# Cross-attention scores on four 32-row strips of the array, keys masked four ways, and the order of all engines planned anew

### What is the reference?

```python
q = (x @ wq + bq).reshape(B, Sq, H, D).transpose(0, 2, 1, 3)
k = (y @ wk + bk).reshape(B, -1, H, D).transpose(0, 2, 1, 3)
scores = jnp.einsum('bhqd,bhkd->bhqk', q, k) / jnp.sqrt(jnp.asarray(D, x.dtype))
attn = jax.nn.softmax(scores, axis=-1)
...
x = x + jnp.tanh(g_xattn[0]) * _L0_xattn_ref(_layernorm(x, axis=-1), ctx_768, ...)
x = x + jnp.tanh(g_ffn[0]) * _L0_ffn_ref(_layernorm(x, axis=-1), ...)
x = x + jnp.tanh(g_xattn[1]) * _L1_xattn_ref(_layernorm(x, axis=-1), ctx_768, ...)
x = x + jnp.tanh(g_ffn[1]) * _L1_ffn_ref(_layernorm(x, axis=-1), ...)
```

### What does the change do?

- A score step of the cross-attention now multiplies 32 rows of the queries (four heads of width 8) with the same 32 rows of the keys. The four steps of a unit lie in four row strips of the array and go out one behind the other, into four banks.
- Heads lie in their natural order. `KM` holds four masked copies of the keys instead of 16, with the factor of the scores in the mask; one operation per layer makes it instead of four.
- There are six `XS` buffers instead of three.
- In the feed-forward, the six nodes' maxima stand in 16 rows of the contraction instead of 8, so that one copy could serve all heads. `HALVES` holds every unit, so two copies stay. The paths for `SCALED`, `X_BY_ACT` and `TOGETHER` are added with empty lists and aren't taken.
- The cost table, the copies given to VectorE (`BY_DVE`), `TURNS`, `LIFT` and the seed are new, and with them the order of all engines.

```diff
-KROWS = MROW + 2 * GM
+KROWS = MROW + 2 * 8
...
+SCALED = []
+X_BY_ACT = []
+HALVES = list(UNITS)
...
-NXS, NMP, NXQ = 3, 3, 2
+NXS, NMP, NXQ = 6, 3, 2
...
+def pe_rows():
+
+    return 'PE', 0.21, 0.85
...
-                work['s', kind, c, t, g] = [pe(1240), dve(308, 308), act(308)]
+                work['s', kind, c, t, g] = [pe_rows(), dve(308), act(77, True, 4)] if (c, t, g) in X_BY_ACT else [pe_rows(), ('DVE', .90, .96), ('ACT', .37, .46)]
...
-                if s_[0:2] == ('s', 'X') and s_[4] and (s_[0:4] + (s_[4] - 1,), 0) not in ends:
+                if engine == 'PE' and rows_open and s_ != rows_open or s_[0:2] == ('s', 'X') and s_[4] and s_ != rows_open:
                     at = 1e9
...
+                    size -= 3 if name == 'xs' and s_[4] == 0 else 0
...
-                    at = max(at, min(0.0 if b is None else ends[b] + HOP if b in ends else 1e9 for b in bank_free))
+                    at = max(at, sorted(0.0 if b is None else ends[b] + HOP if b in ends else 1e9 for b in bank_free)[3 if s_[0:2] == ('s', 'X') and s_[4] == 0 else 0])
...
-        KM = sb("km", [P, 16, SK])
+        KM = sb("km", [P, 4, SK])
...
-                    W('masked', ('km', c, g))
-                    pe.matmul(bank[:, 0:4 * SK], XQT[nth['xq', c, t] % NXQ][:], KM[:, 4 * g:4 * g + 4, :].rearrange("p h t -> p (h t)"), start=True, stop=True).then_inc(sems[written(s_)], 1)
+                    W('masked', ('km', c))
+                    rows = slice(32 * g, 32 * g + 32)
+                    pe.matmul(bank[:, 0:4 * SK], XQT[nth['xq', c, t] % NXQ][rows, :], KM[rows, :, :].rearrange("p h t -> p (h t)"), start=True, stop=True).then_inc(sems[written(s_)], 1)
...
-                    dve.tensor_tensor(KM[:, 4 * g:4 * g + 4, :], KXS[:].unsqueeze(1).broadcast_to([P, 4, SK]), MASK[:, 4 * g:4 * g + 4].unsqueeze(2).broadcast_to([P, 4, SK]),
+                    dve.tensor_tensor(KM[:, :, :], KXS[:].unsqueeze(1).broadcast_to([P, 4, SK]), MASK.unsqueeze(2).broadcast_to([P, 4, SK]),
...
-    sel_f = np.zeros((8, 8, SQ), np.uint16)
+    sel_f = np.zeros((16, 8, SQ), np.uint16)
     for part in range(2):
-        for r in range(4):
-            sel_f[4 * part + r, r::4, :] = one
+        for h in range(8):
+            sel_f[8 * part + h, h, :] = one
+    scale = f(DH['X']) ** f(-0.5)
+    mask = np.where(np.arange(P)[:, None] % 32 // DH['X'] == np.arange(4), scale, f(0)).astype(f)
```

More of the change, by code:

```diff
@@ L44, with biases, max_of, groups @@
 KEYS_BY_DMA = (0, 2)
-BY_DVE = [('ctxT', 'F', 0, 1), ('ctxT', 'F', 2, 0), ('ctxT', 'F', 2, 3), ('ctxT', 'F', 5, 0), ('ctxT', 'X', 0, 0), ('ctxT', 'X', 0, 1),
[5 rows of a table removed]
+BY_DVE = [
[5 rows of a table added]
+]
 FAST = [(1, 1), (2, 0), (3, 0), (4, 0), (5, 0)]
 KEYS = [('X', 0, -1)] + TILE_KEYS + [('F', c, -1) for c in range(1, NN)] + [('X', 1, -1)]
-EDGES_USED = [(k, c) for k in ('prep', 'prepb') for c in range(NN)]
+ALONE = tuple(range(NN))
+TOGETHER = [c for c in range(NN) if c not in ALONE]
+EDGES_USED = [('prep', c) for c in range(NN)] + [('prepb', c) for c in ALONE] + [('prepB',)] * bool(TOGETHER)
+def biases(c):
+    return ('prepb', c) if c in ALONE else ('prepT',)
+SCALED = []
+X_BY_ACT = []
+HALVES = list(UNITS)
+def max_of(c, t, g):
+    return g if (c, t) in HALVES else 0
+def groups(c, t):
+    return range(2 if (c, t) in HALVES else 1)
+def max_heads(c, t, g):
+    return (GM * g, GM) if (c, t) in HALVES else (0, 2 * GM)
 def query_step(kind, c, t):
@@ L88 @@
 SWITCH = 0.097
-TILED = ('pv', 'prepb')
+TILED = ('pv', 'prepb', 'prepB')
 HALF = ('mT', 'qx', 'kx')
 TO_FP32 = 0.08
-NXS, NMP, NXQ = 3, 3, 2
+NXS, NMP, NXQ = 6, 3, 2
 def pvb(kind, c):
@@ L138, in pe, with act @@
     return 'PE', cycles / 2400.0, cycles / 2400.0 + 0.17
-def act(n, bias=False):
-    extra = 0.09 if bias else 0.0
-    return 'ACT', 0.00083 * n + 0.07 + extra, 0.00083 * n + 0.17 + extra
+def pe_rows():
+    return 'PE', 0.21, 0.85
+def act(n, bias=False, times=1):
+    each = 0.00081 * n + 0.07 + (0.07 if bias else 0.0)
+    return 'ACT', times * each, times * each + 0.10
 def dve(*ops):
@@ L155, in by, with spread_by @@
     return dve(n) if step in BY_DVE else act(n, bias)
+def spread_by(step, n):
+    return ('DVE', 0.00058 * n + 0.16, 0.00058 * n + 0.24) if step in BY_DVE else ('ACT', 0.00098 * n + 0.11, 0.00098 * n + 0.21)
 def pool(*ops):
@@ L164 @@
 DMA_FROM = 8.6
+COLD = 10.3
 def dma(busy, us):
@@ L183, in attention @@
                 work['s', kind, c, t, h] = [pe(518 if c else 540), dve(512)]
+            for g in groups(c, t):
+                n = max_heads(c, t, g)[1]
+                work['mp', kind, c, t, g], work['mT', kind, c, t, g] = [dve(0, 0) if c else dve(4 * n, 0, 0)], [pe(134), spread_by(('mT', kind, c, t, g), P * n)]
             for g in range(2):
-                work['mp', kind, c, t, g], work['mT', kind, c, t, g] = [dve(0, 0) if c else dve(16, 0, 0)], [pe(134), by(('mT', kind, c, t), 512)]
                 for kt in range(4):
@@ L189, in attention @@
             work['pv', kind, c, t, j] = [pe(60 + 520 * pvb(kind, c))]
-        work['otc', kind, c, t], work['otT', kind, c, t] = [by(('otc', kind, c, t), 256)], [pe(516), dve(16, 128)]
+        work['otc', kind, c, t], work['otT', kind, c, t] = [by(('otc', kind, c, t), 256)], [pe(516), ('DVE', .49, .53) if kind == 'X' else ('DVE', .44, .48)]
         work['ctxT', kind, c, t] = [pe(260), by(('ctxT', kind, c, t), 128, kind == 'F')]
     def norm(tag, t):
-        work['ls', tag, t], work['ln', tag, t], work['xT', tag, t] = [dve(128, 0, 0), pool(300)], [dve(128)], [pe(260), by(('xT', tag, t), 128)]
+        work['ls', tag, t], work['ln', tag, t], work['xT', tag, t] = [('DVE', .61, .73), ('Pool', .63, .63)], [('DVE', .26, .28)], [pe(260), by(('xT', tag, t), 128)]
     for L in (0, 1):
         work['xv', L], work['kb', 'X', L, -1] = [pe(512), dve(128)], [pe(308), act(77, True)]
-        for g in range(4):
-            work['km', L, g] = [dve(308)]
+        work['km', L] = [dve(308)]
         for t in range(NT if L == 0 else 1):
             norm('X%d' % L, t), attention('X', L, t)
-            work['xq', L, t], work['wox', L, t], work['xb', L, t] = [pe(512), by(('xq', L, t), 128, True)], [pe(512), dve(128)], [pool(128)]
+            work['xq', L, t], work['wox', L, t], work['xb', L, t] = [('PE', .22, .58), by(('xq', L, t), 128, True)], [('PE', .22, .74), ('DVE', .38, .40)], [('Pool', .41, .42)]
     for t in range(NT):
@@ L209, in all_steps @@
             by_pe = splitter(('kb',) + k) == 'DVE'
-            work[('kb',) + k], work[('ks',) + k] = [pe(4 * w)] + ([act(w, True), dve(w)] if by_pe else [act(w, True)]), [dve(50, 128) if by_pe else pool(w, w, w, w)]
+            work[('kb',) + k], work[('ks',) + k] = [('PE', .00178 * w, .00178 * w + .16)] + ([act(w, True), ('DVE', .37, .39)] if by_pe else [act(w, True)]), [('DVE', .56, .58) if by_pe else ('Pool', .00716 * w + .93, .00716 * w + .93)]
             if by_pe:
-                work[('kx',) + k + (0,)] = work[('kx',) + k + (1,)] = [pe(1600), by(('kx',) + k, 512)]
+                work[('kx',) + k + (0,)], work[('kx',) + k + (1,)] = ([pe(1600), by(('kx',) + k + (g,), 512)] for g in range(2))
             else:
@@ L216, in all_steps @@
         work['load_f', c] = [('SP', .9, .9), dma(1.25, 2.9)]
-        work['prep', c], work['prepb', c], work['pn', c] = [pe(1540), dve(384)], [pe(1600), dve(0)], [pool(256)]
-        work['vb', c] = [pe(2050), by(('vb', c), 512)]
+        work['prep', c], work['pn', c] = [('PE', .67, .95), by(('prep', c), 384) if c in SCALED else dve(384)], [pool(256)]
+        if c in SCALED:
+            work['pe', c] = [pool(384)]
+        if c in ALONE:
+            work['prepb', c] = [('PE', .60, .72), dve(0)]
+        work['vb', c] = [('PE', .89, 1.05), by(('vb', c), 512)]
+    if TOGETHER:
+        work['bz',], work['prepB',], work['prepT',] = [pool(396, 12)], [pe(60 + 1560), by(('prepB',), 128)], [pe(260), dve(0)]
     for c, t in UNITS:
-        work['wq', c, t] = [pe(512)] + ([act(128, True), dve(128, 0, 128)] if (c, t) in FAST else [act(128, True), pool(128, 128, 128, 128)])
+        work['wq', c, t] = [pe(512)] + ([act(128, True), ('DVE', .85, .90)] if (c, t) in FAST else [act(128, True), ('Pool', 1.85, 1.85)])
         if (c, t) in FAST:
             for g in range(2):
-                work['qx', 'F', c, t, g] = [pe(1600), by(('qx', 'F', c, t), 512)]
+                work['qx', 'F', c, t, g] = [pe(1600), by(('qx', 'F', c, t, g), 512)]
         else:
@@ L227, in all_steps @@
         if c < NN - 1:
-            work['wo', c, t] = [pe(1030), dve(128)]
+            work['wo', c, t] = [('PE', .44, .64), ('DVE', .26, .28)]
     for j in range(24):
@@ L247, in needs @@
     if k == 'wq':
-        return [node_made(*a), ('prep', a[0]), ('prepb', a[0])]
+        return [node_made(*a), ('prep', a[0]), biases(a[0])]
     if k in ('qx', 'qw'):
@@ L253, in needs @@
     if k == 's' and a[0] == 'X':
-        return [('xq',) + a[1:3], ('km', a[1], a[3])]
```

(154 more changed lines are left out.)

31 lines of the change are left out of this document (18 added, 13 removed), and 94 rows, old and new, of tables (BY_DVE, LIFT, TURNS).

### What does the profiler show before the change?

How to read it: one execution, slowest core, us unless ns; L and a number is a source line. 1 busy time by engine, 2 the same in 40 slices (tenths; PEclk the granted TensorE clock), 3 DMA queues, 4 the chain that set the end, 5 groups by cost and what they waited for, 6 DMA issues and landing times. The chain is left out here.

```text
span 241.8 us, 7460 instructions; the slowest of 8 cores (235.6 to 241.8 us)
## 1 busy us (share of the span) xinstructions
PE 225.8 (93%) x2789; PEld 182.7 (76%) x2789; DVE 172.6 (71%) x468; ACT 132.0 (55%) x272; POOL 57.0 (24%) x100
## 2 busy tenths in 40 slices
PE   6979999999999999999997989999999889799996
PEld 4668878997888768676665666866778766699995
DVE  4578899669999689998784895888664343382551
ACT  3167663236868726886667288888767116233100
POOL 5112228726324503604525120000000010000000
PEclk9999999769999999999999999999999999998888
DMA  6899602463987986469787573500740000000000
GB/s 131 160 248 163 251 3 47 89 139 94 262 190 149 236 198 173 116 113 281 152 190 197 147 163 67 146 3 3 195 69 3 3 0 1 3 0 0 3 0 11
DMA packets 24962, 26.59 MB, mean 110 GB/s; under 512 B 13240, under 2 KB 19128, under 8 KB 24312
## 3 DMA queue, kind: packets, MB, share of 16 engines
q1 hardware_dynamic: 24816, 26.00, 45.1%
q10 hardware_dynamic: 112, 0.13, 0.2%
HBM read 19.76 MB, written 6.36 MB: 108 GB/s over the span
## 5 line engine op out<-in xcount | busy, mean ns | idle before, releaser
L1161 ACT ACTIVATE pt<-bank 128x512 f32<-128x512 f32 x112 | 59.0, 611 | 9.1 <-PE bank L910 8.9
L1368 DVE TENSOR_REDUCE nm<-bank 128x1 f32<-128x512 f32 x88 | 56.5, 683 | 8.7 <-PE bank L884 8.5
L910 PE MATMUL bank<-qaf,kaf 104*128 104x128 bf16 x480 | 35.2, 219 | 1.2 <-ACT qaf L1144 0.9
L910 PEld LDWEIGHTS bank<-qaf,kaf 104*128 104x128 bf16 x480 | 28.9, 97 | 7.0 <-issue 3.6
L928 PE MATMUL bank<-pt,vf 128*32 128x128 f32 x896 | 30.7, 276 | 0.3 <-ACT pt L1161 0.3
L928 PEld LDWEIGHTS bank<-pt,vf 128*32 128x32 f32 x896 | 22.7, 109 | 6.4 <-ACT pt L1161 3.8
L884 PE MATMUL bank<-kaf,qaf 96*128 96x512 bf16 x88 | 26.0, 380 | 0.1
L1523 POOL TENSOR_TENSOR rstd<-ve,neghalf 128x1 f32<-128x1 f32 x11 | 6.2, 560 | 75.8 <-DVE ve L1215 57.8
L1371 DVE TENSOR_REDUCE ft<-bank 128x4 f32<-128x512 f32 x32 | 20.3, 684 | 2.1 <-PE bank L890 1.9
L872 PE MATMUL bank<-km,xqt 128*128 128x308 f32 x40 | 14.3, 476 | 0.7 <-DVE xqt L1232 0.7
L1073 ACT ACTIVATE xs<-xs 128x308 f32<-128x308 f32 x20 | 9.2, 460 | 10.4 <-DVE xs L1365 10.4
(11 more groups left out here) (179 smaller groups left out, 437.4 us busy)
## 6 DMA issues: line engine op xcount, KB each, us to landing
kaf<-k_parts SPq DMA_DIRECT2D x5, 768.0 KB, 6.6
edge<-in_f_edges SPq DMA_DIRECT2D x6, 384.0 KB, 12.4
wg<-in_moe_gate SPq DMA_DIRECT2D x8, 256.0 KB, 5.7
wu<-in_moe_up SPq DMA_DIRECT2D x8, 256.0 KB, 5.4
edge<-in_moe_down SPq DMA_DIRECT2D x8, 256.0 KB, 5.7
qaf<-q_parts SPq DMA_DIRECT2D x10, 192.0 KB, 4.0
k_parts<-kp SPq DMA_DIRECT2D x5, 384.0 KB, 4.0
k_parts<-kp SPq DMA_DIRECT2D x5, 256.0 KB, 4.6
```

What stands on the lines that cost most here:

```text
L910: last = pe.matmul(bank[:, P * r:P * r + P], kk[0:KROWS, h, P * kt:P * kt + P], q[0:KROWS, h, :], start=True, stop=True)
L1161: act.activation(pt(s_)[:, :, :], bank[:, :].rearrange("p (a t) -> p a t", a=4), ACT.Exp, scale=float(DH[kind]) ** -0.5).then_inc(sems['ex ...
L1368: dve.tensor_reduce(m[:, h:h + 1], bank[:], AX.X, ALU.max, negate=True).then_inc(sems[read(s_)], 1)
```

### How long did it take before?

| what | before |
| --- | --- |
| time, median of 3 runs | 243.81 us (242.38 to 244.62) |
| profiled execution, slowest core | span 241.8 us |
| spans of all cores in it | 235.6 to 241.8 us |
| TensorE matmul busy | 225.8 us (93%) |
| TensorE weight load busy | 182.7 us (76%) |
| VectorE busy | 172.6 us (71%) |
| ScalarE busy | 132.0 us (55%) |
| GpSimd busy | 57.0 us (24%) |

### What did the forecast say?

TensorE, busy for 47.30 us of the first 52 us, was taken as nearest its limit. From 243.8 us, 3.7 us there and 0.3 us from the second layer were taken off, giving 239.8 us, range 235.5 to 244.0 us.

### Did it help?

The edit cost 3.6% of the run time.

The kernel became slower: 252.01 us, median of 4 runs (250.83 to 252.79), against 243.34 us for the kernel before on the same chip. The ratio is 1.0358, with a 95% interval from 1.0305 to 1.0411, which is 8.7 us. Executions with a lower clock on one half of the chip, or over 1.5% above the fastest of the same kernel, are left out of all medians and ratios here.

A forecast was written before the change was run, and what follows sets the result against it.

The forecast's parts named there:

- The new order of all engines: All engines planned anew: not priced from rows, nothing in the sum, given 2 to 3 us either way.
- Row strips run at once, about three for one: Cross-attention scores: 20 matmuls fall from 10.4 us to some 3.4 us, freeing 7 us of TensorE.
- The masking falls by 3.1 us of VectorE: Key masking for cross-attention: from 8 operations of 515 ns to 2, 3.1 us of VectorE.
- 0.3 us from the second layer: Second cross-attention layer, 192 to 205 us, a chain of single steps: counted as 0.3 us saved.
- Two thirds of the freed 5.6 us reach the end: First 52 us: of 5.6 us of TensorE freed by 16 of 20 score matmuls, 3.7 us counted.
- The rival: Strips cost 0.52 us each, bank wait adds 2 to 4 us in first 52 us; slower by over 1%: 0.13.

### Why was the prediction wrong?

The forecast was 239.8 us, 1.6% faster; the kernel took 252.01 us, 3.6% slower.

- **The new order of all engines was put at nothing in the sum, with 2 to 3 us either way: this is the step that failed.** The new order is the main cause of the loss, and it was worth about 7 us. With the same operations, but planned by the start times of the old plan and with VectorE making the copies that it made before, the kernel took 243.5 us, a ratio of 1.0068 (1.0016 to 1.0121) to the kernel before and not 1.0358. With the new order kept and the scores back on the whole array the ratio was 1.0489 (1.0402 to 1.0576).
- **What the order does.** It puts the products of the first node's weights ahead of three sets of transposes, though their load lands at about 16 us. TensorE stops for 2.4 to 5.4 us and then runs at half clock, for 6.8 or 10.2 us from the fall on, on every core. With 16 filler matmuls in that stop, and nothing else changed, no core fell there and the ratio was 1.0168: 4.6 of the 8.7 us. The other 4.1 us are what the fillers left. They go with the rest of the order, where the first node's values start at 51.5 us in the place of 46.9 us with the clock up; which of its waits costs how much was not taken apart. The order led by the old plan had late clocks too (half rate until 21 to 22 us on three cores) and lost little, so a half clock there does not cost the same in every order.
- **Row strips run at once, about three for one: right.** The scores' busy time fell from 14.3 to 5.7 us. At full clock the four strips of a unit took 0.80 us together when nothing stood between them, and the four whole-array scores in the same order took 2.24 us, so 2.8 to one; for all five units that is about 4 us at full clock, near the forecast's 3.4 us. The Trainium skill, in "TensorE: Matmul & The Clock Gate", section "Measured speedup vs the span model", has a speedup of 3.07 for four row tiles with 512 columns; the trace is near it with 2.8 for 308 columns. That holds for strips that follow one another: alone, a strip took 0.78 us against 0.68 us for a whole-array score.
- **The masking falls by 3.1 us of VectorE: right**, 3.9 to 1.0 us; no run shows what that alone was worth at the end.
- **0.3 us from the second layer: not there.** In the chain that ended last, the way from the normalisation ahead of the second cross-attention to the one ahead of the experts took 13.18 us before and 13.33 us after.
- **Two thirds of the freed 5.6 us reach the end, since TensorE is nearest its limit in the first 52 us: not so here.** TensorE's work there fell by 2.6 us, and the first node's values started at 53.0 us in the place of 46.9 us. A busy share of 91% was read as a limit, while what the order made TensorE wait for and the clock at which it then ran moved the time more. Within the new order the strips may have saved some 3 us (1.0489 less 1.0358), near the forecast's size, but the intervals of the two ratios touch.
- **The rival, strips that don't overlap and a wait for four banks, 246.5 us:** the right side for the wrong reason, and 5.5 us short. The strips overlapped.
- **A cost of the strips that neither side named.** With the strips alone, in the old order, the kernel took 248.25 us in its fastest execution, with TensorE at half rate until 19 to 34 us, where the kernel before reached the full rate at 11 to 13 us. With 4 filler matmuls behind the first strips the ratio was 1.0137 (1.0034 to 1.0241). So in the old order the whole-array scores had also been what brought the clock up early. In the changed kernel, with the first unit's strips side by side and 10 filler records around them, the clock is up at 9 to 13 us, and is lost in the stop.

### What carries over to other kernels?

Price a new order by its in-order waits: for each load find where its first user stands in the engine's order, and count what is queued behind it. Fillers of no use in a TensorE stop of 2.4 to 5.4 us won 4.6 us here, although the work behind the stop began no earlier: that was the price of the half clock behind it. So look at the granted clock before calling a busy engine a limit. Moving the late load's user alone moved the stop to the next load and won nothing. With the slowest of eight cores as the metric, a wait that is only sometimes long (0.95 us on one core, 3.00 us on another) counts at its longest.

### What did the runs show of the hardware?

- With the strips alone in the old order TensorE was busy for 9.64 of the 10 us from 10 to 20 us, and yet ran at half rate; the kernel before was busy for 8.46 us there and ran at full rate. The work of the slow one was for the most part transposes and single strips; no run here parts the one from the other. The same window of the kernel before:

```profile
10.00:20.00 10.00, 8.46 (x60) 6.58 (x62) 7.48 (x24) 5.08 (x13) 1.67 (x3) 1.00 1.04 223
```

- For the kernel with the strips alone, the window of that core gives a granted clock of 1.00 for this stretch, while four transposes take 1.06 to 1.11 us and not 0.60 us. The first record of the clock comes at 28 us there, and what lies ahead of it is shown as 1.00. In the first 30 us the durations tell the rate, not the clock column:

```profile
10.00:20.00 10.00, 9.64 (x34) 6.95 (x34) 6.10 (x19) 3.84 (x9) 1.16 (x2) 1.00 1.01 210
```
